# The last attention batch's weighted values behind the next scores, the shared expert's first products between them, and routing steps moved to other slots

**Profile.** How to read it: one execution, slowest core, us unless ns; L and a number is a source line. 1 busy time by engine, 2 the same in 40 slices (tenths; PEclk the granted TensorE clock), 3 DMA queues, 4 the chain that set the end, 5 groups by cost and what they waited for, 6 DMA issues and landing times. The chain is left out here.

```text
span 1027.8 us, 25601 instructions
## 1 busy us (share of the span) xinstructions
PE 985.7 (96%) x10965; PEld 815.7 (79%) x10965; DVE 654.7 (64%) x1611; ACT 530.2 (52%) x787; POOL 105.7 (10%) x116
## 2 busy tenths in 40 slices
PE   6799999999999999899879999999999999999997
PEld 4577777777777777677668799999989999999996
DVE  6777786767757677576637534444467666767673
ACT  5476666766666665566642212121236555555552
POOL 2000000000020001100002300000110332123211
PEclk9999999999999999999969999999999999999999
DMA  7833243523355333643523301010458786687661
GB/s 249 140 70 72 58 79 70 111 50 70 84 103 109 53 71 92 87 83 67 95 68 105 116 21 42 21 41 21 137 169 241 233 236 218 216 243 235 211 210 56
DMA packets 144747, 119.55 MB, mean 116 GB/s; under 512 B 85566, under 2 KB 123454, under 8 KB 144628
## 3 DMA queue, kind: packets, MB, share of 16 engines
q1 hardware_dynamic: 135204, 98.11, 37.9%
q0 software_dynamic: 6544, 16.46, 6.1%
q10 hardware_dynamic: 2880, 3.29, 0.9%
HBM read 85.52 MB, written 13.56 MB: 96 GB/s over the span
## 5 line engine op out<-in xcount | busy, mean ns | idle before, releaser
L441 PE MATMUL bank<-arena_f32r 128*128 128x512 f32 (+2 forms) x1344 | 336.7, 402 | 11.5 <-DVE arena_f32r L765 9.6
L441 PEld LDWEIGHTS bank<-arena_f32r 128*128 128x128 f32 (+2 forms) x1344 | 236.1, 181 | 79.0 <-DVE arena_f32r L722 10.2
L630 ACT ACTIVATE probs<-score_banks 128x1600 f32<-128x1600 f32 x96 | 144.7, 1507 | 79.7 <-PE score_banks L459 79.7
L1361 PE MATMUL bank<-xnT_hi,arena_f32r 128*128 128x224 f32 (+2 forms) x896 | 177.2, 293 | 0.0
L1361 PEld LDWEIGHTS bank<-xnT_hi,arena_f32r 128*128 128x128 f32 x896 | 144.8, 191 | 2.2
L1361 PE MATMUL bank<-xnT_lo,arena_f32r 128*128 128x224 f32 (+2 forms) x448 | 130.9, 292 | 0.0
L1379 ACT ACTIVATE hT_hi<-arena_f 128x224 fp32r<-128x224 f32 (+2 forms) x96 | 42.3, 441 | 158.7 <-DVE arena_f L1386 158.7
L474 PE MATMUL bank<-probs,values 128*17 128x100 f32 (+1 forms) x3072 | 87.9, 257 | 10.9 <-ACT probs L630 10.5
L474 PEld LDWEIGHTS bank<-probs,values 128*17 128x17 f32 (+1 forms) x3072 | 64.7, 99 | 40.8 <-issue 21.5
L1386 DVE TENSOR_TENSOR arena_f<-bank,arena_f 128x224 f32<-128x224 f32 (+2 forms) x95 | 42.5, 447 | 76.7 <-PE bank L1361 76.6
L1361 PEld LDWEIGHTS bank<-xnT_lo,arena_f32r 128*128 128x128 f32 x448 | 85.5, 191 | 1.4
(11 more groups left out here) (224 smaller groups left out, 1718.1 us busy)
## 6 DMA issues: line engine op xcount, KB each, us to landing
arena_f<-L_ffn_w_gate_up SPq DMA_DIRECT2D x48, 512.0 KB
arena_f<-L_ffn_w_down SPq DMA_DIRECT2D x24, 512.0 KB
arena_f<-ctx SPq DMA_DIRECT2D x15, 722.0 KB, 4.2
w_raw<-L_ffn_w_gate_up SPq DMA_DIRECT2D x16, 512.0 KB
w_raw<-L_ffn_w_down SPq DMA_DIRECT2D x8, 512.0 KB
x_rows<-x_all SPq DMA_DIRECT2D x4, 800.0 KB
x_all<-x_rows POOLq DMA_DIRECT2D x4, 768.0 KB, 10.7
arena_f<-L_ffn_shared_gate_up SPq DMA_DIRECT2D x6, 512.0 KB
```

The lines of the kernel that those rows point to most:

```text
L441: product = PE.matmul(bank[0:rows, :], k.srcT[PLACE[t] % 2][a][:, j, 0:rows], weight, start=(m == 0), stop=(m == 11))
L630: A.activation(k.probs[n % 2][:], k.score_banks[:, :, 0:GH * k.N].rearrange("p j (r n) -> p j r n", r=GH), ACT.Exp, scale=float(HD) ** -0. ...
L1361: made = PE.matmul(bank[:, 0:width], weight[a][:, i, :], xs[x][:, i, 0:width], start=(i == 0 and n == 0), stop=(i == k.KD - 1 and n == 2))
```

**Old kernel.**

- median of 3 runs: 1026.11 us (1020.02 to 1028.01)
- profiled execution, its own time: 1029.8 us
- its span: 1027.8 us
- TensorE matmul busy: 985.7 us (96%)
- VectorE busy: 654.7 us (64%)
- ScalarE busy: 530.2 us (52%)
- GpSimd busy: 105.7 us (10%)
- mean granted TensorE clock: 0.983

**Computes.**

```python
def _L0_xattn_ref(x, context, Wq, Wk, Wv):
    ...
    q = _rmsnorm(q)
    k = _rmsnorm(k)
    scores = jnp.einsum('bhnd,bhmd->bhnm', q, k) * scale
    attn = jax.nn.softmax(scores, axis=-1)
    out = jnp.einsum('bhnm,bhmd->bhnd', attn, v)
    return out.transpose(0, 2, 1, 3).reshape(b, n, NHEADS * HEAD_DIM)

def _moe_forward(hidden_states, router_w, w_gate_up, w_down, shared_gate_up, shared_down, top_k=K):
    ...
    router_logits = x @ router_w.T
    topk_vals, topk_ids = jax.lax.top_k(router_logits, top_k)
    gate = jax.nn.sigmoid(topk_vals.astype(jnp.float32)).astype(x.dtype)
    xs = (x[:, None, :] * gate[:, :, None]).reshape(-1, d)
    ...
    routed = routed.reshape(-1, top_k, d).sum(1)
    shared = _silu_mul(x @ shared_gate_up) @ shared_down
    return (routed + shared).reshape(b, s, d)

x = x + jnp.tanh(g_xattn[0]) * _L0_xattn_ref(_layernorm(x, axis=-1), ctx_2048, L0_xattn_Wq, L0_xattn_Wk, L0_xattn_Wv)
x = x + jnp.tanh(g_ffn[0]) * _L0_ffn_ref(_layernorm(x, axis=-1), L0_ffn_router_w, L0_ffn_w_gate_up, L0_ffn_w_down, L0_ffn_shared_gate_up, L0_ffn_shared_down)
```

**Patch.** The weighted values of the last batch, and of one unit of the batch before, are put behind the scores of the next unit in TensorE's program. Between them come the gate and up products of the second half of the shared expert's first round, in four parts. These go to the banks of the first half, which VectorE copies to SBUF. The second round's products go to the score banks. The first down weights are split two slots before the last weighted values' eviction is issued; the normalised rows of the third chunk and the statistics of three batches of the last chunk are made in the last batch's slots. The routing of the first two chunks is spread over more slots, their rows are reloaded later, and the stores ahead of that come seven slots later; one low part of the packed keys is made three slots later in every batch. The routing of the last two chunks starts two steps later in the shared expert.

```diff
--- before.py
+++ after.py
@@ -52,7 +52,7 @@
 RMS_TILES = (slice(0, 2), slice(3, 4), slice(2, 3))
 RMS_OF = (0, 0, 2, 1)
 PACK_SLOTS = (18, 19, 31, 22)
-PACK_LOW_SLOTS = (20, 25, 33, 24)
+PACK_LOW_SLOTS = (23, 25, 33, 24)
 
 PV_SLOT = 2
 X_PARTS = ((0, 1), (1, 2), (2, 4), (4, 8), (8, 12), (12, 16))
@@ -62,17 +62,23 @@
 EARLY = 2
 ROUTE_START = (120, 216)
 ROUTER_SLOT = 112
-ROUTE_TURN = (14, 18, 26, 38)
-ROUTE_NORMAL = (10, 14, 22, 34)
-ROUTE_LOGITS, ROUTE_BACK, ROUTE_RANK = 42, 50, 62
-ROUTE_GATED = (54, 55, 59, 60)
-ROUTE_RELOAD = 68
+ROUTE_TURN = (18, 26, 42, 50)
+ROUTE_NORMAL = (4, 5, 28, 29)
+ROUTE_LOGITS, ROUTE_BACK, ROUTE_RANK = 66, 90, 98
+ROUTE_GATED = (94, 95, 100, 101)
+ROUTE_RELOAD = 124
 
 
 FIRST_LOAD_SLOT = 343
 FIRST_SLOTS = (347, 348, 353, 354)
 FIRST_LOW_SLOTS = (348, 349, 356, 357)
 FIRST_PRODUCT_SLOTS = (351, 355)
+FIRST_COPY_SLOTS = (361, 362)
+SECOND_PRODUCT_SLOTS = (365, 369, 373, 377)
+
+DOWN_SLOT = 381
+LATE_NORMAL_SLOTS = (363, 364, 367, 368)
+LATE_STATS_SLOTS = (371, 372, 376)
 PAIR = ((0, 0), (0, 1), (1, 0))
 
 
@@ -201,6 +207,7 @@
     k.w_raw = [carve(P, [PART], F32) for _ in range(2)]
     k.rows += [carve(P, [D], F32) for _ in range(2)]
     k.hidden = [carve(P, [max(k.width)], F32) for _ in range(2)]
+    k.up_first = carve(P, [k.width[0]], F32)
     k.w_raw += [carve(P, [PART], F32), late("w_raw3", [P, PART], F32)]
     k.w_split = [[[carve_r(P, [PART], F32R) for _ in range(2)] for _ in range(3)]]
     k.xnT = [xnT0, [t[:] for t in k.xnT1], [carve_r(P, [KD, k.width[2]], F32R) for _ in range(2)]]
@@ -278,7 +285,8 @@
         sem(n) for n in ("logits_made", "logits_copied", "logits_turned", "gate_tanh", "ranked", "xs_made"))
     k.counts_made, k.sweeps_v = (sem(n) for n in ("counts_made", "sweeps_v"))
 
-    k.first_high, k.first_low, k.spill_moved = (sem(n) for n in ("first_high", "first_low", "spill_moved"))
+    k.first_high, k.first_low, k.first_copied, k.spill_moved = (
+        sem(n) for n in ("first_high", "first_low", "first_copied", "spill_moved"))
     k.shared_down, k.x2_made, k.y_cleared = (sem(n) for n in ("shared_down", "x2_made", "y_cleared"))
     k.first = sweep_semaphores(sem, "first", it0=16, u0=4)
     k.again = sweep_semaphores(sem, "again", it0=0, u0=0)
@@ -325,6 +333,12 @@
 
 def scoring(k, s):
     return [(b, s - 24 * b) for b in range(k.B) if 0 <= s - 24 * b < 40]
+
+
+def pv_slot(k, b, u):
+
+
+    return 4 * u + (4 if b == k.B - 1 or (b, u) == (k.B - 2, 4) else PV_SLOT)
 
 
 def route_offsets(s):
@@ -380,7 +394,7 @@
                 if i == out_slots(k, b)[z]:
                     pe_turn_outputs(k, PE, w, b, z)
             for u in range(6):
-                if i == 4 * u + PV_SLOT:
+                if i == pv_slot(k, b, u):
                     pe_weighted_values(k, PE, w, b, u // 3, u % 3)
         for c, o in route_offsets(s):
             for j in range(CT):
@@ -395,6 +409,9 @@
         for which in range(2):
             if s == FIRST_PRODUCT_SLOTS[which]:
                 pe_gate_up(k, k.first, PE, w, 0, 0, 0, which, k.xnT[0], k.width[0])
+        for n in range(4):
+            if s == SECOND_PRODUCT_SLOTS[n]:
+                pe_gate_up(k, k.first, PE, w, 0, 0, 1, n // 2, k.xnT[0], k.width[0], n % 2, 2)
     return w
 
 
@@ -520,7 +537,7 @@
                     act_pack_high(k, A, w, b, t)
         for b, i in scoring(k, s):
             for z in range(2):
-                if i == 12 * z + 8 + PV_SLOT + 1:
+                if i == pv_slot(k, b, 3 * z + 2) + 1:
                     act_take_outputs(k, A, w, b, z)
         if s == ROUTER_SLOT:
             w.wait_ge(k.router_in, 16)
@@ -536,6 +553,8 @@
         for n in range(4):
             if s == FIRST_SLOTS[n]:
                 act_first_high(k, A, w, n)
+        if s == DOWN_SLOT:
+            act_part_high(k, k.first, A, w, 2)
     return w
 
 
@@ -702,6 +721,17 @@
         for n in range(4):
             if s == FIRST_LOW_SLOTS[n]:
                 dve_first_low(k, V, w, n)
+        for which in range(2):
+            if s == FIRST_COPY_SLOTS[which]:
+                dve_first_copy(k, V, w, which)
+        for j in range(CT):
+            if s == LATE_NORMAL_SLOTS[j]:
+                dve_route_normal(k, V, w, EARLY, j)
+        for step in range(CT - 1):
+            if s == LATE_STATS_SLOTS[step]:
+                dve_layer_norm(k, V, w, 1, k.NCH - 1, step)
+        if s == DOWN_SLOT:
+            dve_part_low(k, k.first, V, w, 2)
     return w
 
 
@@ -742,7 +772,7 @@
     before = ln_done(x1, c) - 1 - RSQRT_STEPS
     if 0 <= step < end - first:
         if x1:
-            w.wait_ge(k.x1_made, 2 * end)
+            w.wait_ge(k.x1_made, 2 * (first + step + 1))
         else:
             w.wait_ge(k.x_in[c], 16)
         V.bn_stats(k.ln_raw[:, first + step, :], k.x_all[0:k.N, first + step, :]).then_inc(k.ln_v, 1)
@@ -881,7 +911,7 @@
     if c < EARLY:
         wait_turn_bank(k, w, ("route", c, i))
     elif place < 4:
-        w.wait_ge((k.first.mult, k.first.silu)[place % 2], 1)
+        w.wait_ge((k.first.mult, k.first.silu)[place % 2], 2)
     else:
         c_, i_ = divmod(place - 4, 7)
         wait_route_taken(k, w, c_ + EARLY, i_)
@@ -1092,7 +1122,7 @@
 
 
 def dve_route(k, V, w, c, step):
-    if step < CT:
+    if step < CT and c > EARLY:
         dve_route_normal(k, V, w, c, step)
     if 0 <= step - 3 < CT:
         dve_route_low(k, V, w, c, step - 3)
@@ -1237,7 +1267,7 @@
             if j == SRC_SLOTS[3] + 2 and b + 2 < k.B:
                 sp_load_context(k, SP, w, b + 2)
         for c in range(k.NCH - 1):
-            if s == 24 * CT * (c + 1) + 20:
+            if s == 24 * CT * (c + 1) + 27:
                 sp_store_x1(k, SP, w, c)
         if s == FIRST_LOAD_SLOT:
             w.wait_ge(k.src_low, 4 * k.B)
@@ -1310,6 +1340,13 @@
     V.tensor_tensor(low, src, high.bitcast(F32), SUB).then_inc(k.first_low if n < 2 else k.first.w_low, 1)
 
 
+def dve_first_copy(k, V, w, which):
+    w.wait_ge(k.first.gu, which + 1)
+    w.wait_ge(k.pack_low, 4 * k.B)
+    V.tensor_copy((k.hidden[0], k.up_first)[which][:, 0:k.width[0]],
+                  k.bank[product_bank(k.first, 0, 0, which)][:, 0:k.width[0]]).then_inc(k.first_copied, 1)
+
+
 def act_part_high(k, r, A, w, part):
     u, which = divmod(part, 3)
     w.wait_ge(r.w_in[part % 4], 16 * (part // 4 + 1))
@@ -1333,10 +1370,10 @@
 
     if it >= r.it0:
         return 2 * j + which
-    return which if it else 3 - which if j == 0 else 4 + which
-
-
-def pe_gate_up(k, r, PE, w, it, u, j, which, xs, width):
+    return (3 - which, 4 + 2 * j + which, which)[min(it, 2)]
+
+
+def pe_gate_up(k, r, PE, w, it, u, j, which, xs, width, share=0, shares=1):
     bank = k.bank[product_bank(r, it, j, which)]
     weight = [t[:].rearrange("p (k f) -> p k f", k=k.KD)[:, :, P * j:P * j + P] for t in k.w_split[u % 3][which]]
     taken = (r.silu, r.mult)[which]
@@ -1349,24 +1386,31 @@
         if j == 0:
             w.wait_ge((k.v_copied, k.squared)[which], (k.NMT, k.NMT + 1)[which] * k.B)
         else:
-            w.wait_ge(k.exped, 6 * k.B)
-    elif r.it0 and (it, j) == (1, 0):
-        w.wait_ge(k.finish_v, 4 * k.B)
+            w.wait_ge(k.first_copied, which + 1)
+    elif r.it0 and it == 1:
+        w.wait_ge(k.exped, 6 * k.B)
     elif it <= r.it0:
+        if r.it0 and it == 2:
+            w.wait_ge(k.finish_v, 4 * k.B)
         w.wait_ge(taken, 2 * it + (j if it < r.it0 else 0))
     else:
         w.wait_ge(taken, 2 * it + j - 1)
-    for i in range(k.KD):
+    for i in range(k.KD * share // shares, k.KD * (share + 1) // shares):
         for n, (a, x) in enumerate(PAIR):
             made = PE.matmul(bank[:, 0:width], weight[a][:, i, :], xs[x][:, i, 0:width],
                              start=(i == 0 and n == 0), stop=(i == k.KD - 1 and n == 2))
-    made.then_inc(r.gu, 1)
+    if share == shares - 1:
+        made.then_inc(r.gu, 1)
 
 
 def act_silu(k, r, A, w, it, j, width):
     w.wait_ge(r.gu, 4 * it + 2 * j + 1)
     w.wait_ge(r.h_low, 2 * it + j - 1)
-    A.activation(k.hidden[j][:, 0:width], k.bank[product_bank(r, it, j, 0)][:, 0:width], ACT.Silu).then_inc(r.silu, 1)
+    gate = k.bank[product_bank(r, it, j, 0)]
+    if r.it0 and (it, j) == (0, 0):
+        w.wait_ge(k.first_copied, 1)
+        gate = k.hidden[0]
+    A.activation(k.hidden[j][:, 0:width], gate[:, 0:width], ACT.Silu).then_inc(r.silu, 1)
 
 
 def act_h_high(k, r, A, w, it, j, width):
@@ -1383,7 +1427,11 @@
     h = k.hidden[j][:, 0:width]
     w.wait_ge(r.silu, 2 * it + j + 1)
     w.wait_ge(r.gu, 4 * it + 2 * j + 2)
-    V.tensor_tensor(h, k.bank[product_bank(r, it, j, 1)][:, 0:width], h, MULT).then_inc(r.mult, 1)
+    up = k.bank[product_bank(r, it, j, 1)]
+    if r.it0 and (it, j) == (0, 0):
+        w.wait_ge(k.first_copied, 2)
+        up = k.up_first
+    V.tensor_tensor(h, up[:, 0:width], h, MULT).then_inc(r.mult, 1)
 
 
 def dve_h_low(k, r, V, w, it, j, width):
@@ -1410,7 +1458,7 @@
 
 
     def ahead(p):
```

(12 more changed lines are left out.)

**Outcome.** New time over old: 0.9963, so close to no change.

| | before | after |
|---|---|---|
| median of 13 runs each | 1023.64 us (1020.02 to 1028.23) | 1020.35 us (1018.03 to 1023.96) |
| ratio, 95% interval | | 0.9963 (0.9945 to 0.9982) |
| profiled execution, its span | 1029.8, 1027.8 us | 1020.54, 1018.5 us |
| VectorE busy | 654.7 us | 656.1 us |
| mean granted TensorE clock | 0.983 | 0.990 |

The change gained 3.3 us where 11 were forecast. The two profiled executions differ by 9.3 us, but the one before lies 6 us above its median and the one after on its median, so the spans are not to be subtracted; single stretches are compared.

The account below looks back on a forecast made before the run. TensorE was taken as almost never idle outside the passage, where exponentials held it up. The passage's 13 us less 2 for the clock gave about 11 us: 1015 us, between 1007 and 1024; faster 0.54, same 0.39, slower 0.07.

Parts of the forecast that it names:

- the passage: Between attention and the shared expert, the last batch's strict turn is loosened; second round's products start 13 us sooner, near 525 us.
- the clock: Before 509 us TensorE's clock falls again but returns within a few microseconds; 2 us taken off the gain.
- A unit: Last six units of attention: each costs the larger of two sums; six are some 15 us.
- ScalarE's chain: Per unit in the passage: scores 0.53, exponential 1.51 and about 0.45 of handing over, 2.5 us.
- TensorE's work: Per unit in the passage: 0.53 + 0.88 + half a product, 2.6 us; some 0.6 us more in three units.
- these stalls: Routing turns wait for the second product of gate and up, as short a stall as before the change.
- TensorE is almost never idle, so the order of its work there is worth little: Up to about 500 us and from 580 us, reordering TensorE's work gains little; only the passage counts.
- the later low part of the key packs: Slower case, with clock staying 0.50: scores wait 1 us in each of 14 batches, 1037 us; slower 0.07.

**Why the prediction was right on the passage and wrong on the whole.**

The prediction said that the second round's products would start 13 us sooner, took off 2 us for the clock, and counted 11 us for the whole kernel. The change gained 3.3 us. The reason is that its other half, the routing steps moved to other slots of attention, cost 10.4 us: with only the routing constants and the store's slot changed the kernel took 1034.06 us against 1023.69, and with the passage and the key pack's low part changed, and the routing left where it was, 1010.57 us.

**The passage: right in length, its worth not settled.** A unit (scores, exponential, weighted values) was counted as the larger of ScalarE's chain (2.5 us) and TensorE's work (2.6 us). From the first scores of the last batch to the second round's products the trace after shows 19.3 us; 18.8 were forecast, and 2 more for the clock. The trace before shows 31.7 us, the length from which the gain was counted. With only the routing constants and the store's slot changed the same old passage took 26.8 us, at a granted clock of 1.00 through its scores, where it had been 0.50: 4.9 us of the forecast gain hang on the clock of one execution. The rest did not shift forward quite whole: from there to the end it takes 491.3 us, with or without the moved routing, where it took 489.9. So the passage is worth 31.7 - 19.3 - 1.4 = 11.0 us by one pair of traces, the forecast sum, and 26.8 - 19.3 - 1.4 = 6.1 us by the other. That the 13.1 us of the passage and the key packs together lie near the forecast of 11 is luck in part, for the key packs, counted as a risk, are in them. What is given back shows in TensorE's waits behind that point, which are for the routing of the third and fourth chunk: 1.6, 1.5, 0.9, 0.6 and 0.4 us, 5.0 together, where it had waited 1.9, 0.7 and 0.6 us, 3.2 together. The prediction had called these stalls as short as before.

**The clock: right for this trace.** The forecast was that it falls again near 509 us and comes back within microseconds. The granted clock after was 0.66 from 510 to 515 us and 1.00 from 515 to 520 us, where before it stood at 0.50 from 510 to 530 us, with TensorE waiting up to 1.6 us for an exponential. The Trainium skill, "TensorE: Matmul & The Clock Gate", section "What's actually happening", says that the throttled level is the default and that activity releases it; both traces agree in that the clock came back when TensorE's waits for the exponentials ended. Whether it falls is not fixed by the program: the old passage ran at 1.00 up to 530 us in the kernel with the moved routing, with waits of the same 1.6 us, and the new one at 1.00 from 505 to 525 us in the kernel with only the store of 800 KB put back, where it took 17.9 us. The old passage lost 4.9 us by a fall, the new one 1.4; 2 were taken off.

**"TensorE is almost never idle, so the order of its work there is worth little": this step failed.** An order that makes a full engine wait costs time at once, and the prediction gave the routing's new slots in attention no term at all; they cost 10.4 us. Nor is it quite true of a gain: from 60 to 480 us the kernel before had TensorE busy for 411.5 of 420 us, and orders of work in that stretch are worth several us both ways, as what follows shows. The one loss that the prediction named for a moved step, as the way to a slower kernel, was the later low part of the key packs, 1 us in each of 14 batches. The opposite came: the first batch's scores waited 1.6 us for their queries and not 3.5, and the last batch began 5.8 us sooner with the part moved than without it at the new routing slots, and 9.8 us sooner at the old ones (one trace of each kernel). Two other losses did come:

- *Rows that collide, 5.6 us.* VectorE writes a batch's normalised rows for the routing, and later its gated rows, which GpSimd stores, into the same buffers. The chunks' routings start 96 slots apart (slots 120 and 216). The change put the first chunk's last two gated rows at offsets 100 and 101 (slots 220 and 221) and the second chunk's first two normalised rows at offsets 4 and 5: slots 220 and 221 too, in the same two buffers. So VectorE waited 4.08 and 6.30 us for stores that had only just been asked for, the second of which GpSimd issued behind four list scatters. TensorE then waited 6.15 us for the split source that stood behind these rows in VectorE's program. Before, gated rows and the next chunk's rows were 47 and 50 slots apart. With the first two normalised rows of both chunks put 8 and 11 slots later, and nothing else, the kernel took 1014.73 us instead of 1020.35. The diff shows this collision: it needs only a sum of offsets.
- *Scatters that meet scores, 11.9 us.* The list scatters (indirect DMAs of GpSimd that write the token numbers into the experts' lists) moved from offset 64 to offset 100 of a routing, and there a group of scores falls in their middle. With the rows already later, the 32 score matmuls, 0.53 us elsewhere, took 3.8 us, most of it in pieces of 3 to 5, and the clock fell behind them; this came once for each of the two chunks. Where the scatters stood before, a group of scores began as they began, and took 0.65 us; the next came as they ended, with one gap of 0.46 us. With the rows already later, scatters moved behind attention took the kernel from 1014.73 to 1002.84 us. No row of the kernel before had shown this cost at its size; the single gaps of 0.46 us were its trace.

The two costs are 17.5 us together and the routing's whole cost is 10.4, so the rest of the moved routing gave back some 7 us. The runs show where: with the routing in its old slots, and the passage and key packs as changed, TensorE stood still 4.2 us from 60 to 480 us (3.1 in one wait for a batch's keys, 1.0 in two gaps among scores as the scatters ended) and the kernel took 1010.57 us; with the rows later and the scatters behind attention it did not stand still there, and the kernel took 1002.84 us. How much of these 7.7 us the old slots of the scatters cost was not run by itself.

Why scatters hold up the scores is open. The profile names no engine for these gaps, only "issue", and the kernel with the store of 800 KB at its old slot had them as well (3.7 us). It is not every group of short matmuls: before the change the 32 matmuls of weighted values ran unbroken in 0.88 us while the last scatter was issued. The Trainium skill, "Runtime: NRT & Kernel Launch", section "Instruction fetch mechanics", says that an engine's instructions are refilled in blocks through a DMA queue of its own. A late refill does not fit the changed kernel's second group of six gaps: from 453.4 to 459.6 us the profile's instruction queues moved no packet.

A smaller point: the time was counted from a median of three runs (1026.11 us); with 13 runs the kernel before takes 1023.64 us.

**What to carry to other kernels.**

When steps of two overlapping pipelines are moved, add up their slots: a buffer's last store and its next writer in the same slot make an in-order engine stand for the whole DMA, and every later instruction of that engine with it. That an engine is nearly always busy does not make the order of its work safe to change: every moved step wants a term in the sum, for loss and for gain. A stretch read from one execution holds that execution's clock; here the same passage took 31.7 and 26.8 us. In this kernel the scatters issued by GpSimd are to be kept away from the scores; moving eight of them was worth 11.9 us.

**What the hardware showed that was not expected.**

Four list scatters of GpSimd (about 1.0 us each, every 1.3 us) made a group of 32 short score matmuls take 3.8 us instead of 0.53 us, in gaps of up to half a microsecond with no releaser, ten gaps or 4.4 us over two groups; with the scatters behind attention there were none among the scores. Behind each group the granted clock fell, and the projection of 14 matmuls behind the first took 4.96 us against 3.44.

A store of 200 KB from GpSimd's queue landed 3.7 to 5.4 us after its issue there (four stores, median 4.5). The Trainium skill, "DMA: Bandwidth & Descriptors", section "Anatomy of one DMA — SWDGE (gpsimd) path", gives about 2.0 us and bytes over 436 GB/s, an estimate of 2.5 us by that page; these stores took longer. The first two were issued ahead of a store of 800 KB, the third 3.4 us behind it and the last just ahead of the reload, so these two are at most part of the reason. In the kernel before four such stores took 2.5 to 3.7 us (median 3.4), the shortest as long as the estimate.
